# Attention with first-order fast-max and a gated feed-forward on one core: output projection of three pairs ago, ahead of the norms

**Profiler page.** How to read it: one execution, slowest core, us unless ns; L and a number is a source line. 1 busy time by engine, 2 the same in 40 slices (tenths; PEclk the granted TensorE clock), 3 DMA queues, 4 the chain that set the end, 5 groups by cost and what they waited for, 6 DMA issues and landing times.

```text
span 1016.0 us, 38504 instructions
## 1 busy us (share of the span) xinstructions
PE 928.2 (91%) x15063; PEld 597.4 (59%) x15063; DVE 813.6 (80%) x1949; ACT 716.3 (71%) x1348; POOL 631.4 (62%) x668
## 2 busy tenths in 40 slices
PE   4689999999999989999999999999999999999995
PEld 1356656566665656566565665656666566656663
DVE  6777978788887877888788897888888887887772
ACT  5567777777777767767767776777777776776771
POOL 7465756666666655757666575666666665675663
PEclk9899999999999999999999999999999999999997
DMA  4133353533434343553534435354353644334452
GB/s 137 21 63 75 63 107 64 100 65 75 95 64 104 65 95 64 72 100 62 107 66 79 89 67 103 64 98 69 73 93 68 105 65 98 62 72 90 62 90 46
DMA packets 288820, 80.20 MB, mean 79 GB/s; under 512 B 262016, under 2 KB 288256, under 8 KB 288640
## 3 DMA queue, kind: packets, MB, share of 16 engines
q1 hardware_dynamic: 288640, 77.73, 41.4%
HBM read 11.08 MB, written 4.19 MB: 15 GB/s over the span
## 4 chain that ended last, share of the span: by engine, by line
PE 73%; SPq 8%; issue 6%; DMA 5%; ACT 3%; DVE 3%; POOL 2%; ACTq 0%; POOLq 0%; DVEq 0%
PE b_o L693 9%; PE b_s L667 9%; PE b_n L636 7%; PE b_o L652 7%; PE b_s L584 5%; PE b_s L586 5%; PE b_s L585 4%; DMA oT_lo<-o_lo 4%; PE b_y L584 4%; PE b_o L686 3%; PE b_y L586 2%; PE b_y L585 2%; SPq L383 2%; SPq L386 2%; SPq L369 2%
## 5 line engine op out<-in xcount | busy, mean ns | idle before, releaser
L457 POOL TENSOR_TENSOR w_lo<-weights,w_hi 128x512 f16<-128x512 f32 x256 | 291.5, 1160 | 23.2 <-ACT w_hi L951 19.8
L450 POOL TENSOR_TENSOR norm_inv<-norm_prod,minus_half 128x1 f32<-128x1 f32 x128 | 69.5, 543 | 323.7 <-DVE norm_prod L1195 319.5
L1166 DVE SCALAR_TENSOR_TENSOR weights<-b_s,causal 128x512 f32<-128x512 f32 x256 | 164.8, 686 | 48.6 <-PE b_s L667 48.5
L938 ACT ACTIVATE k_hi<-b_k,norm_inv 128x512 f16<-128x512 f32 x127 | 87.3, 687 | 132.4 <-POOL norm_inv L450 132.4
L951 ACT ACTIVATE w_hi<-weights 128x512 f16<-128x512 f32 x256 | 153.5, 625 | 24.9 <-PE b_o L693 22.4
L463 POOL TENSOR_TENSOR o_lo<-o,o_hi 128x512 f16<-128x512 f32 x127 | 147.6, 1162 | 1.3 <-ACT o_hi L964 1.3
L693 PE MATMUL b_o<-v_hi,w_hi 128*128 128x66 f16 x1024 | 113.9, 195 | 0.0
L693 PE MATMUL b_o<-v_lo,w_hi 128*128 128x66 f16 x1024 | 112.8, 194 | 0.0
L693 PE MATMUL b_o<-v_hi,w_lo 128*128 128x66 f16 x1024 | 112.1, 193 | 0.0
L636 PE MATMUL b_n<-q_sq,head_sum 128*32 128x256 f32 x512 | 81.1, 389 | 30.8 <-ACT k_sq L925 26.2
L1183 DVE TENSOR_REDUCE b_n<-b_n 128x1 f32<-128x256 f32 x128 | 54.9, 429 | 67.4 <-PE b_n L636 66.6
(11 more groups left out here) (255 smaller groups left out, 2976.5 us busy)
## 6 DMA issues: line engine op xcount, KB each, us to landing
x_in<-X SPq DMA_DIRECT2D x16, 256.0 KB, 4.0
x_res<-X SPq DMA_DIRECT2D x16, 256.0 KB, 3.3
out<-out_sb SPq DMA_DIRECT2D x16, 256.0 KB, 2.6
k_tok<-k_hi SPq DMA_TRANSPOSE x128, 2.3
k_tok<-k_lo SPq DMA_TRANSPOSE x128, 2.4
oT_hi<-o_hi SPq DMA_TRANSPOSE x127, 3.2
oT_lo<-o_lo SPq DMA_TRANSPOSE x127, 2.4
wv<-WvT SPq DMA_DIRECT2D x1, 512.0 KB, 3.8
```

What stands on the lines that cost most here:

```text
L457: pool.tensor_tensor(w_lo[:, h], weights[:, h], w_hi[:, h], ALU.subtract).then_inc(w_lo_ready[h], 1)
L1166: dve.scalar_tensor_tensor(out=weights[:, h], in0=b_s_both[:, h].rearrange("p (c q) -> p c q", c=C), scalar=W_SCALE, in1=causal_all, op0=A ...
```

**Starting point.**

| what | value |
|---|---|
| time, median of 3 runs | 1017.33 us (1015.24 to 1018.87) |
| profiled execution, its time | 1017.83 us |
| profiled execution, its span | 1016.0 us |
| granted TensorE clock, mean | 0.986 |
| TensorE matmuls busy | 928.2 us (91%) |
| VectorE busy | 813.6 us (80%) |
| ScalarE busy | 716.3 us (71%) |
| GpSimd busy | 631.4 us (62%) |
| output halves, issue to landing | 3.2 us high, 2.4 us low |

**Computes.**

```python
xn = layernorm(x)
q, k, v = heads(xn @ Wq.T), heads(xn @ Wk.T), heads(xn @ Wv.T)
q = q / max_over_rows(norm(q))                  # one number for each head
k = k / max_over_rows(norm(k))
num = cumsum(v) + einsum('hnd,hnde->hne', q, cumsum(k[..., :, None] * v[..., None, :]))
den = arange(1, n + 1) + einsum('hnd,hnd->hn', q, cumsum(k))
s = concat_heads(num / den) @ Wo.T + bo
g = silu((silu(xn @ wg.T) * (xn @ wu.T)) @ wd.T)  # hidden width 384, weights of 8 bits
out = x + s * g
```

**Modification.** The outputs are turned into three buffers instead of two. TensorE projects the outputs of pair `u - 3` between the feed-forward piece and the norms, where it had projected those of pair `u - 2` after the states. What follows from the last part of a batch goes a pair later: mixing, the turning of the mixed rows, the residual, the store and the next load of the residual. The sum of the layer-normed rows of the next batch and its split go a pair earlier.

```diff
-        oT_hi = sb("oT_hi", [P, 2, C, P], F16)
-        oT_lo = sb("oT_lo", [P, 2, C, P], F16)
+        oT_hi = sb("oT_hi", [P, 3, C, P], F16)
+        oT_lo = sb("oT_lo", [P, 3, C, P], F16)
...
             def turn_outputs_hi(u):
-                if some(u - 1):
-                    sp.wait_ge(y_part, u - 1)
+                if some(u - 2):
+                    sp.wait_ge(y_part, u - 2)
                 sp.wait_ge(o_hi_ready, u + 1)
-                sp.dma_start(oT_hi[:, u % 2], o_hi[:, u % 2].rearrange("p c h e -> p (c h e)"), transpose=True)\
-                    .then_inc(oT_hi_in[u % 2], 16)
+                sp.dma_start(oT_hi[:, u % 3], o_hi[:, u % 2].rearrange("p c h e -> p (c h e)"), transpose=True)\
+                    .then_inc(oT_hi_in[u % 3], 16)
...
# SyncE, body
+                    if t == 4 and not first:
+                        store(b - 1)
+                        load_residual(b)
                     if t == 3:
-                        if not first:
-                            store(b - 1)
-                            load_residual(b)
...
# TensorE, body
                     if t == 7:
                         ffn_down(b)
 
-                    if t == 3 and not first:
+                    if first and t == 3:
+                        pe.wait_ge(wo_hi_ready, 1)
+                        pe.wait_ge(wo_lo_ready, 1)
+                    if not (first and t < 3):
+                        project_out(u - 3)
+
+                    if t == 3 and not last:
+                        pe.wait_ge(xc_lo_ready, b + 2)
+                    if t == 4 and not first:
                         pe.wait_ge(out_ready, b)
-                    if t == 4 and not last:
-                        pe.wait_ge(xc_lo_ready, b + 2)
...
                     states(u, half, pair, NP * b + (4 if t < 4 else 8))
 
-                    if first and t == 2:
-                        pe.wait_ge(wo_hi_ready, 1)
-                        pe.wait_ge(wo_lo_ready, 1)
-                    if not (first and t < 2):
-                        project_out(u - 2)
                     if more:
                         spread_norms(n)
...
-                    if t == 2 and not first:
+                    if t == 2 and not last:
+                        sum_xn(b + 1)
+                    if t == 3 and not first:
                         turn_mixed(b - 1)
-                    if t == 3 and not last:
-                        sum_xn(b + 1)
...
             batches(body)
+            project_out(PAIRS - 3)
             project_out(PAIRS - 2)
...
# ScalarE, body
-                    if t == 4 and not last:
+                    if t == 3 and not last:
                         copy_xc(b + 1)
...
# VectorE, body
+                    if t == 3 and not last:
+                        split_xc(b + 1)
                     if t == 3 and not first:
+                        mix(b - 1)
+                    if t == 4 and not first:
                         add_residual(b - 1)
-                    if t == 4 and not last:
-                        split_xc(b + 1)
...
-                    if t == 2 and not first:
-                        mix(b - 1)
```

More of the change, by code:

```diff
@@ L310, in build @@
         o_lo_ready = sem("o_lo_ready")
-        oT_hi_in = [sem("oT_hi_in0"), sem("oT_hi_in1")]
-        oT_lo_in = [sem("oT_lo_in0"), sem("oT_lo_in1")]
+        oT_hi_in = [sem(f"oT_hi_in{i}") for i in range(3)]
+        oT_lo_in = [sem(f"oT_lo_in{i}") for i in range(3)]
         oT_ps_last = sem("oT_ps_last")
@@ L365, in turn_outputs_hi @@
             def turn_outputs_hi(u):
-                if some(u - 1):
-                    sp.wait_ge(y_part, u - 1)
+                if some(u - 2):
+                    sp.wait_ge(y_part, u - 2)
                 sp.wait_ge(o_hi_ready, u + 1)
-                sp.dma_start(oT_hi[:, u % 2], o_hi[:, u % 2].rearrange("p c h e -> p (c h e)"), transpose=True)\
-                    .then_inc(oT_hi_in[u % 2], 16)
+                sp.dma_start(oT_hi[:, u % 3], o_hi[:, u % 2].rearrange("p c h e -> p (c h e)"), transpose=True)\
+                    .then_inc(oT_hi_in[u % 3], 16)
             def turn_outputs_lo(u):
-                if some(u - 1):
-                    sp.wait_ge(y_part, u - 1)
+                if some(u - 2):
+                    sp.wait_ge(y_part, u - 2)
                 sp.wait_ge(o_lo_ready, u + 1)
-                sp.dma_start(oT_lo[:, u % 2], o_lo[:, u % 2].rearrange("p c h e -> p (c h e)"), transpose=True)\
-                    .then_inc(oT_lo_in[u % 2], 16)
+                sp.dma_start(oT_lo[:, u % 3], o_lo[:, u % 2].rearrange("p c h e -> p (c h e)"), transpose=True)\
+                    .then_inc(oT_lo_in[u % 3], 16)
             def turn_rows(b):
@@ L460, in outputs_lo @@
                 pool.wait_ge(o_hi_ready, u + 1)
-                if some(u - 1):
-                    pool.wait_ge(oT_lo_in[u % 2], 16 * (u // 2))
+                if u >= 2:
+                    pool.wait_ge(oT_lo_in[(u - 2) % 3], 16 * ((u - 2) // 3 + 1))
                 pool.tensor_tensor(o_lo[:, u % 2], o[:, u % 2], o_hi[:, u % 2], ALU.subtract)\
@@ L703, in project_out @@
                 else:
-                    pe.wait_ge(oT_hi_in[u % 2], 16 * (u // 2 + 1))
-                    pe.wait_ge(oT_lo_in[u % 2], 16 * (u // 2 + 1))
+                    pe.wait_ge(oT_hi_in[u % 3], 16 * (u // 3 + 1))
+                    pe.wait_ge(oT_lo_in[u % 3], 16 * (u // 3 + 1))
                 if t == 0 and some(mixed_before):
                     pe.wait_ge(mixed_ready, mixed_before)
-                split_product(b_y[:, :], [w[:, t, :] for w in wo_p], (oT_hi[:, u % 2], oT_lo[:, u % 2]),
+                split_product(b_y[:, :], [w[:, t, :] for w in wo_p], (oT_hi[:, u % 3], oT_lo[:, u % 3]),
                               start=(t == 0), stop=(t == NP - 1)).then_inc(y_part, 1)
@@ L960, in copy_outputs @@
                 act.wait_ge(o_ready, u + 1)
-                if some(u - 1):
-                    act.wait_ge(oT_hi_in[u % 2], 16 * (u // 2))
+                if u >= 2:
+                    act.wait_ge(oT_hi_in[(u - 2) % 3], 16 * ((u - 2) // 3 + 1))
                     act.wait_ge(o_lo_ready, u - 1)
@@ L1100, in _ @@
             act.wait_ge(oT_ps_last, 1)
-            act.wait_ge(y_part, PAIRS - 2)
-            act.activation(oT_hi[:, (PAIRS - 1) % 2], b_q[:, :].rearrange("p (c q) -> p c q", c=C), ACT.Copy)\
+            act.wait_ge(y_part, PAIRS - 3)
+            act.activation(oT_hi[:, (PAIRS - 1) % 3], b_q[:, :].rearrange("p (c q) -> p c q", c=C), ACT.Copy)\
                 .then_inc(oT_hi_last, 1)
@@ L1439, in _ @@
             dve.wait_ge(oT_hi_last, 1)
-            dve.tensor_tensor(oT_lo[:, (PAIRS - 1) % 2], b_q[:, :].rearrange("p (c q) -> p c q", c=C),
-                              oT_hi[:, (PAIRS - 1) % 2], ALU.subtract).then_inc(oT_lo_last, 1)
+            dve.tensor_tensor(oT_lo[:, (PAIRS - 1) % 3], b_q[:, :].rearrange("p (c q) -> p c q", c=C),
+                              oT_hi[:, (PAIRS - 1) % 3], ALU.subtract).then_inc(oT_lo_last, 1)
             mix(NB - 1)
```

**Estimate beforehand.** TensorE, busy for 91% of the span, was taken to bound the kernel. 48 us of closing gaps less 38 us of an opening one gave 10 us, 1017 to 1007 us; predicted 1006 us, range 988 to 1020 us.

**After the run.** New time over old: 0.9742, so faster.

The changed kernel takes 991.11 us (990.34 to 991.54, 4 runs) against 1017.42 us (4 runs) for the kernel before on the same chip: ratio 0.9742, 95% interval 0.9723 to 0.9761. That is 26 us less, where 10 to 11 us less was forecast and 988 to 1020 us was the range. The profiled execution has a span of 988.5 us and took 990.34 us.

What follows compares the result with a forecast made beforehand.

Steps and rivals of the forecast that it cites:

- The norms were said to wait 30.8 us: TensorE's norms wait for the squares of keys, 30.8 us; the projection's 0.65 us fills most, leaving 5 us.
- The projection was said to wait 22 us: TensorE's projection waits for turned low halves of outputs, 22 us in 127 pairs; outputs one pair older landed long before.
- One gap was said to open: Between states and spreading, TensorE waits for VectorE's norm reduction and columns: 0.3 us a pair, 38 us over 126 pairs.
- The low half of the state: It ends at 568.73, still before its reader in the new order, so no second gap follows.
- mixing, residual and stores: These lie off TensorE's path; mixing moves by one pair and stays off that path.
- The strongest way to the slower side: Norms 0.4 us later delay VectorE's reduction in half the pairs; spreading waits 0.6 us; 1025 us; slower by over 0.3%: 0.20.

**Why the prediction was wrong.**

The main cause of the outcome is the age of the outputs. With outputs three pairs old, three buffers and the projection left behind the states, the kernel took 984.25 us against 1019.33 us before (ratio 0.9651). With the new place alone it took 1133.42 us. In the change as made, the place takes back 6.6 us of span from what the age gives.

Waits are measured here by distance: from the start of the last TensorE matmul of one group to the start of the first of the next, less the same distance where nothing is waited for.

Point by point:

- **The norms were said to wait 30.8 us, of which 26 us would close. This term of the sum failed most.** The mechanism was right, the size was not. 30.8 us is idle time in the profile, the time with no matmul under way, and it misses the part of each wait that lies under the shown end of the matmul before. The second pair of a batch before the change shows this:

```profile
535.52 0.38 PE L585 MATMUL b_s<-x_lo,wg_hi 128*128 128x512 f16 x1
535.74 0.38 PE L586 MATMUL b_s<-x_hi,wg_lo 128*128 128x512 f16 x1
536.20 0.41 PE L636 MATMUL b_n<-q_sq,head_sum 128*32 128x256 f32 x2
```

  From L586 to L636 there are 0.46 us, where the changed kernel has 0.31 us between the projection and the norms, so 0.15 us is waiting. Of this 0.08 us is idle time (536.12 to 536.20 us), and 0.07 us lies under the modelled tail of the last matmul. By distances the waits were 39 us, and 35 us of them closed (0.281 us a pair over 125 pairs), 9 us more than forecast. Perfetto Trace Analysis of the Trainium skill, section Identifying the Most-Contended Engine, says that the busy share of matmuls is not a good measure of how close a kernel is to the roofline, because pipelined matmuls look smaller in the trace. In this trace one looks longer than its share, 0.38 us shown and 0.22 us between starts, so that busy time comes out too large and idle time too small.

- **The projection was said to wait 22 us for the turned outputs.** Right in kind, and short by 5 us: with the age alone the distances between states and projection fell by 27 us (43.1 to 16.2 us). The forecast scaled 14.1 us of a middle stretch by the number of pairs; over the whole kernel the idle time was 28.8 us, of which 4.3 us stayed. Of its cause nothing had been said: with the two turns of the layer-normed rows left out in 13 batches the kernel before took 998.95 us in place of 1018.7 us, and the distance before the projection in the fourth pair of a batch fell from 1.44 to 0.29 us. So most of the wait, the 1.3 us in that pair, was the SyncE queue, held by those turns.

- **One gap was said to open between the states and the spreading of norms, 38 us.** The size was right, by luck: errors in its terms cancel. TensorE was to start the spreading 0.25 to 0.34 us after the norm columns; in one pair of the changed kernel it starts 0.04 us after them (537.03 to 537.07 us). Against that, 0.07 us of the wait lies under the modelled tail of the states, and the two records of the spreading, 0.03 us apart behind the projection, are now 0.13 us apart. The distances grew by 0.20 and 0.10 us a pair, 0.30 us together, or 38 us in 126 pairs. Not in the forecast were 3 us more in the second pair of each batch, where the projection of keys now waits 0.2 us for the low half of the keys before them. That the 0.20 us are VectorE's reduction was shown: with 32 of 256 columns reduced, the changed kernel took 970.64 us in place of 991.11 us.

- **The low half of the state was said to be ready before its reader, and mixing, residual and stores to lie off the path.** It held. Idle time before the first matmul that needs the state went from 0.6 to 1.4 us, and nothing in the fourth or fifth pair waits for mixing.

- **The clock was left out.** Before the change the engine was granted half of its clock in short stretches. One began right after the longest wait of its region, which the chain of waits shows: the outputs land at 371.97 us behind 2.3 us without a matmul, and the scores that follow take 1.40 us in place of 0.78 us.

```profile
369.44 2.53 DMA oT_lo<-o_lo
371.97 0.14 issue
372.11 0.38 PE b_y L584
372.48 0.22 PE b_y L585
372.70 0.28 PE b_y L586
372.97 0.22 PE b_n L642 x2
373.19 1.40 PE b_s L667 x24
```

  Engine times of that stretch, the granted clock behind the sum of each engine's busy time:

```profile
372.90:376.40 3.50, 3.50 (x72) 3.39 (x71) 2.16 (x5) 0.97 (x2) 1.67 (x2) 0.54 0.35 70
```

  0.54 is nearly all of the stretch at 1.2 GHz in place of 2.4 GHz. Between 60 and 970 us there are three such stretches before and none after. The distances inside the groups of matmuls that the change does not touch are 5 us less in all (scores 2.6, products with the state and the sums 1.0, norms 0.7, own outputs 0.5, sums of rows 0.4).

The sum as measured: 35 and 27 us closed, 38 and 3 us opened, 5 us of clock, which makes 26 us; the spans differ by 27.5 us and the medians by 26.3 us. The forecast had 48 less 38, or 10 us. The two closing terms were 9 and 5 us too small, the clock (5 us) and the keys (3 us) were missing. Against a difference of two large terms, such errors weigh heavily.

The strongest way to the slower side, VectorE behind at the reduction in half of the pairs, did not come about: the spreading stands 0.31 us behind the states in six of the eight pairs of a batch, 0.34 us in the second and 0.43 us in the first.

**What to carry to other kernels.**

Where a result comes back by DMA to an engine that is the bottleneck, ask first how many steps old it may be when it is used: one more buffer took away 27 us of waits here, and made a place possible in which the younger result cost 114 us. When work is moved to fill one wait, look at what it was covering where it stood; here gaps of 38 and 3 us opened for the 35 us that closed, and with the outputs already a pair older the new place made the kernel 6.6 us longer. And on an engine whose instructions overlap, size a wait by the distance between starts against the same distance without a wait, not by the idle time.

**What the runs showed of the hardware.**

- A turn through the SyncE queue had a price here that did not go with its size: 1.22 us of queue time for 128x128 elements of 2 bytes as for 128x512. DMA: Bandwidth & Descriptors of the Trainium skill, section Issuing engines are not separate DMA queues, calls the time to initiate a DMA usually small against the DMA itself; here it is 1.2 of the 2.4 us from issue to landing, and the measured share decides.
- The two records of one float32 matmul with a stationary operand of 128x128 start 0.03 us apart behind a float16 matmul of 512 columns (the projection), and 0.13 us apart behind the short matmuls of the states. The latter holds where TensorE waited for the norm columns and also where it did not: with the reduction cut to 32 columns they were ready 0.11 us before the spreading started. Moving from one place to the other cost 12.9 us over 126 pairs. The weight loads of the spreading, first before the change and then in that kernel, show a difference:

```profile
537.86 0.41 PEld L642 LDWEIGHTS b_n<-norm_cols,head_rows 128*128 128x128 f32 x2
541.72 0.30 PEld L642 LDWEIGHTS b_n<-norm_cols,head_rows 128*128 128x128 f32 x2
```

  The first matmul starts at 538.07 and 541.72 us: behind the projection the load starts 0.21 us ahead of it, under the last matmul of the projection, and behind the states together with it. That this is the cause is not shown.
- Half of the clock was granted for some 3 us right after a single wait of 2.3 us. With those waits gone no such stretch appears between 60 and 970 us, in the changed kernel and in that with the age alone. With the place alone, where waits of 0.6 to 2.0 us stand in seven of the eight pairs of a batch, four such stretches lie in that part. In both kernels they begin within 1.5 us after the longest distances ahead of the projection: three of 2.5, 2.3 and 2.0 us before the change, four of 3.1, 2.5, 2.4 and 2.3 us with the place alone. That the waits are their cause is not shown: no run was made for it.
